# Moving the two operands of the matmuls to other SBUF offsets in a two-branch graph kernel

## The chip, the cores and the metric

The kernel runs on one core of one Trainium2 chip. The metric is the device time of one execution in microseconds (us). TensorE (PE) multiplies, ScalarE (ACT) and VectorE (DVE) prepare operands and take results out of PSUM, SyncE (SP) issues most loads. A matmul has two operands in SBUF: the stationary one (128x128, loaded by a LDWEIGHTS that the profile lists as PEld) and the streamed one (128x512 here).

## The reference

There are 4096 nodes with 128 features, one adjacency matrix of 4096x4096, and two branches that share it: one on the layer-normed input `x`, one on a second feature matrix `x2`.

```python
def conv(x, a, eps, W, b):
    ax = a @ x
    h = ax + (1.0 + eps[0]) * ax
    for i in range(3):
        h = relu(h @ W[i].T + b[i])
    return h

h = maximum(layernorm(x), 0.0)
out1 = conv(h, adj, eps1, W1, b1)
out2 = conv(x2, adj, eps2, W2, b2)
y = x + concatenate((out1, out2), axis=1) @ Wm.T + bm
```

All inputs are float32.

## The kernel before

**Splitting.** Every float32 operand is split into a rounded part (`_hi`, type fp32r) and a rest (`_lo`), and a product is the sum of three: hi x hi, hi x lo, lo x hi. ACT writes `adj_hi`, DVE subtracts it from `adj_raw` to get `adj_lo`; the same goes for the features (`feat_hi`, `feat_lo`), the weights (`w_hi`, `w_lo`) and the activations of the small layers (`act_hi`, `act_lo`).

**Tiling.** The output is made in 8 groups of 512 nodes. For a group, adjacency comes in 8 tiles of 4 blocks, a tile being 128x2048 float32 (1 MB), in a ring of 4 buffers. In `add_blocks` (L586) each block of 128 source nodes gives, for each branch, three matmuls of 128x512: `feat_hi` and `feat_lo` against `adj_hi`, then `feat_hi` against `adj_lo`. That is 24 matmuls for a tile, 192 for a group and 1536 in all. The features are the stationary side (a block is 0x200 bytes of a partition), the adjacency is the streamed side (a block is 0x800 bytes of a partition).

**Layers.** A finished group goes through three layers of both branches and a merge. These are done between tiles of the next group: `layer` and `merge` call `product` (L676), 6 matmuls each, with `w_hi` or `w_lo` stationary and `act_hi` or `act_lo` streamed. A group has four such bursts of six: 24 matmuls. The last group ends differently: its x2 branch has three bursts of three at L676, and its last products are float32 matmuls of 256 columns (L732, L737, L753) on `w_raw` and `act_full`, each of which stands as two records in the profile.

**Order.** It is written out by hand. Semaphores tell PE when a tile's `adj_hi` and `adj_lo` are there (`adj_hi_done`, `adj_lo_done`), and ACT and DVE when a ring buffer is free (`tile_used`). The first two groups share the features' preparation: groups 0 and 1 are aggregated together for the first three tiles.

**Where tensors lie.** SBUF tensors are given addresses in the order in which the kernel names them: `sb(...)` calls, each starting at the next multiple of 32 bytes. The first, `adj_raw`, is at 0x4080 of each partition. In the built program this gives:

| tensor | before | above a multiple of 0x800 | after | above a multiple of 0x800 |
|---|---|---|---|---|
| adj_raw, adj_hi, adj_lo (streamed) | 0x4080, 0xc080, 0x14080 | 0x80 | the same | 0x80 |
| feat_hi, feat_lo (stationary) | 0x1c080, 0x24080 | 0x80 | 0x20180, 0x28180 | 0x180 |
| w_raw, w_hi, w_lo (stationary) | 0x302a0, 0x312a0, 0x322a0 | 0x2a0 | 0x30180, 0x31180, 0x32180 | 0x180 |
| act_hi, act_lo, act_full (streamed) | 0x33720, 0x34720, 0x35720 | 0x720 | 0x1c080, 0x1d080, 0x1e080 | 0x80 |
| x2_raw, x_raw | 0x2c080, 0x2e080 | 0x80 | 0x33180, 0x35180 | 0x180 |

Block kb of the features lies kb x 0x200 above the start of its branch, and weight matrix i lies i x 0x200 above the start of its tensor. A streamed operand of 512 columns is always 0x800 bytes long and begins at its tensor's offset.

Of the kernel before, what the change touches and what calls it, by code (L numbers as in the profile page):

```python
# [17 lines left out]
F32R = mybir.dt.float32r  # L18
# [3 lines left out]
P = 128  # L22
ROWS = 512
# [3 lines left out]
LAYERS = 3  # L27
# [5 lines left out]
def gnn_kernel(nc, adj_tiles, adj_first, adj_next, x, x2, x_t, weights_t, biases, eps, out_t):  # L33
# [4 lines left out]
    MATS = 2 * LAYERS + 2  # L38
# [11 lines left out]
    with ExitStack() as ctx:  # L50
        def sb(name, shape, dt=F32):
            return ctx.enter_context(nc.sbuf_tensor(name, shape, dt))
# [9 lines left out]
        adj_hi = sb("adj_hi", [P, RING, TILE_COLS], F32R)  # L62
        adj_lo = sb("adj_lo", [P, RING, TILE_COLS], F32R)

        feat_hi = sb("feat_hi", [P, 2, KBS * P], F32R)
        feat_lo = sb("feat_lo", [P, 2, KBS * P], F32R)
        x2_raw = sb("x2_raw", [P, STAGE, CHUNK])
        x_raw = sb("x_raw", [P, STAGE, CHUNK])
        stats = sb("stats", [P, BATCH_COLS, 6])
        mean_var = sb("mean_var", [P, BATCH_COLS, 2])  # L70
        variance = sb("variance", [P, BATCH_COLS])
# [4 lines left out]
        rstd = sb("rstd", [P, 2, BATCH_COLS])  # L76
        shift = sb("shift", [P, 2, BATCH_COLS])

        w_raw = sb("w_raw", [P, MATS * P])
        w_hi = sb("w_hi", [P, MATS * P], F32R)  # L80
        w_lo = sb("w_lo", [P, MATS * P], F32R)

        warm = sb("warm", [P, ROWS], mybir.dt.bfloat16)
        act_scratch = sb("act_scratch", [P, 2])

        bias = sb("bias", [P, 2 * LAYERS + 1])
        eps_sb = sb("eps_sb", [P, 2])
        agg_scale = sb("agg_scale", [P, 2])

        act_hi = sb("act_hi", [P, 2, ROWS], F32R)  # L90
        act_lo = sb("act_lo", [P, 2, ROWS], F32R)
        act_full = sb("act_full", [P, 2, ROWS])
        h_full = act_full
        x_res = sb("x_res", [P, ROWS])
        y_sb = sb("y_sb", [P, ROWS])

        acc = [bank("acc_x2"), bank("acc_h")]
        layer_ps = [[bank(f"layer_ps{i}{b}") for b in (X2, H)] for i in range(2)]
# [693 lines left out]
```

## Time and profile before

| what | value |
|---|---|
| median of 3 runs | 407.08 us (406.98 to 407.24) |
| the profiled execution | 407.35 us |
| its span, first to last instruction | 405.6 us |
| PE busy | 400.7 us, 99% of the span |
| PE loading weights (beside the matmuls) | 326.3 us, 80% |
| DVE busy | 241.2 us, 59% |
| ACT busy | 184.9 us, 46% |
| granted TensorE clock | 0.999 of full speed |

The busy time of PE counts a matmul from its start to its modelled end, and neighbours overlap, so it doesn't tell how near the matmuls stand to each other. That is read from start times: the chain that ended last lists PE's work in pieces, with a count of matmuls and a length for each piece, and length by count is the distance from one matmul's start to the next one's, called pitch below.

### The profile page before, as it was taken

The page shows a single profiled execution, that of the slowest core. Times are in us where ns is not written, and L with a number is a line of the kernel's source. Part 1 is how long each engine was busy: PE and PEld are TensorE (multiplying, and loading weights), DVE is VectorE, ACT ScalarE, POOL GpSimd, SP SyncE. Part 2 cuts the span into 40 slices and gives each one's busy share as a digit, 9 for nine tenths or more (in the row PEclk, how much of TensorE's full clock was granted, in tenths as well). Part 3 has the DMA queues.
Part 4 walks back from the last instruction along what each step waited for, and adds up shares of the span by engine and source line. Part 5 has one row for each costly group of instructions (what it writes and reads, how often), then busy time and mean ns, then how long its engine had stood idle before and what let it go on. Part 6 is the DMA issues. An engine that isn't in the chain of part 4 may idle for free.

```text
span 405.6 us, 4694 instructions
## 1 busy us (share of the span) xinstructions
PE 400.7 (99%) x1745; PEld 326.3 (80%) x1745; DVE 241.2 (59%) x318; ACT 184.9 (46%) x187; POOL 0.2 (0%) x4
## 2 busy tenths in 40 slices
PE   8999999999999999999999999999999999999997
PEld 3888888888888888888888888888888888888884
DVE  5999865675666526755367535657266562846533
ACT  6879875244355142541623416335163441536212
POOL 0000000000000000000000000000000000000000
PEclk9999999999999999999999999999999999999999
DMA  8997874724652817338172582635625455440100
GB/s 297 418 408 299 294 278 165 305 104 155 230 181 108 287 75 284 130 118 295 61 301 104 172 293 61 250 115 219 235 103 207 162 200 206 120 194 0 53 2 27
DMA packets 15132, 76.19 MB, mean 188 GB/s; under 512 B 1936, under 2 KB 2192, under 8 KB 7312
## 3 DMA queue, kind: packets, MB, share of 16 engines
q1 hardware_dynamic: 12240, 71.18, 47.5%
q10 hardware_dynamic: 2880, 4.86, 3.6%
q8 instruction: 7, 0.11, 0.1%
q14 instruction: 5, 0.04, 0.0%
HBM read 73.93 MB, written 2.10 MB: 187 GB/s over the span
## 4 chain that ended last, share of the span: by engine, by line
PE 97%; DMA 1%; DVE 0%; SPq 0%; ACT 0%; DVEq 0%; issue 0%
PE acc_x L586 38%; PE acc_h L586 38%; PE layer_ps L586 9%; PE layer_ps L676 8%; PE merge_ps L676 2%; PE layer_ps L618 1%; DMA adj_raw<-adj_first 1%; PE layer_ps L732 1%; ACT adj_hi L247 0%; DVE act_full L567 0%; DVE y_sb L572 0%; PE merge_ps L753 0%; PE spare_ps L737 0%; PE merge_ps L737 0%; PE acc_x L732 0%; SPq L188 0%
## 5 line engine op out<-in xcount | busy, mean ns | idle before, releaser
L403 DVE TENSOR_TENSOR adj_lo<-adj_raw,adj_hi 128x2048 fp32r<-128x2048 f32 x48 | 109.4, 2289 | 61.0 <-ACT adj_hi L237 61.0
L237 ACT ACTIVATE adj_hi<-adj_raw 128x2048 fp32r<-128x2048 f32 x48 | 90.4, 1909 | 27.4 <-issue 25.0
L586 PE MATMUL acc_x<-adj_hi,feat_hi 128*128 128x512 f32 x224 | 87.5, 390 | 0.0
L586 PE MATMUL acc_x<-adj_hi,feat_lo 128*128 128x512 f32 x224 | 87.3, 390 | 0.0
L586 PE MATMUL acc_h<-adj_hi,feat_hi 128*128 128x512 f32 x224 | 87.2, 389 | 0.0
L586 PE MATMUL acc_h<-adj_hi,feat_lo 128*128 128x512 f32 x224 | 87.2, 389 | 0.0
L288 ACT ACTIVATE act_full<-layer_ps,bias 128x512 f32<-128x512 f32 x42 | 28.9, 689 | 101.6 <-PE layer_ps L676 101.4
L586 PE MATMUL acc_h<-adj_lo,feat_hi 128*128 128x512 f32 x224 | 60.1, 390 | 0.0
L586 PE MATMUL acc_x<-adj_lo,feat_hi 128*128 128x512 f32 x224 | 60.0, 389 | 0.0
L410 DVE CAST act_hi<-act_full 128x512 fp32r<-128x512 f32 x56 | 23.7, 423 | 54.8 <-ACT act_full L288 54.8
L586 PEld LDWEIGHTS acc_x<-adj_hi,feat_hi 128*128 128x128 f32 x224 | 42.0, 188 | 9.2
L586 PEld LDWEIGHTS acc_x<-adj_hi,feat_lo 128*128 128x128 f32 x224 | 42.1, 188 | 9.1
L586 PEld LDWEIGHTS acc_h<-adj_hi,feat_hi 128*128 128x128 f32 x224 | 42.1, 188 | 8.8
L586 PEld LDWEIGHTS acc_h<-adj_hi,feat_lo 128*128 128x128 f32 x224 | 42.0, 188 | 8.7
L586 PEld LDWEIGHTS acc_x<-adj_lo,feat_hi 128*128 128x128 f32 x224 | 42.0, 188 | 8.7
L586 PEld LDWEIGHTS acc_h<-adj_lo,feat_hi 128*128 128x128 f32 x224 | 42.0, 188 | 8.7
L430 DVE TENSOR_TENSOR adj_lo<-adj_raw,adj_hi 128x2048 fp32r<-128x2048 f32 (+2 forms) x21 | 37.0, 1779 | 9.9 <-ACT adj_hi L247 9.9
L412 DVE TENSOR_TENSOR act_lo<-act_full,act_hi 128x512 fp32r<-128x512 f32 x56 | 38.8, 692 | 1.9
L247 ACT ACTIVATE adj_hi<-adj_raw 128x2048 fp32r<-128x2048 f32 (+2 forms) x21 | 31.3, 1502 | 4.8 <-issue 2.4
L283 ACT ACTIVATE act_full<-acc_x,agg_scale 128x512 f32<-128x512 f32 x6 | 4.1, 690 | 46.7 <-PE acc_x L586 46.7
L586 PE MATMUL layer_ps<-adj_hi,feat_hi 128*128 128x512 f32 x56 | 21.8, 389 | 0.0
L586 PE MATMUL layer_ps<-adj_hi,feat_lo 128*128 128x512 f32 x56 | 21.8, 389 | 0.0
(75 smaller groups left out, 251.1 us busy)
## 6 DMA issues: line engine op xcount, KB each, us to landing
adj_raw<-adj_tiles SPq DMA_DIRECT2D x61, 1024.0 KB, 4.8
x_raw<-x SPq DMA_DIRECT2D x15, 256.0 KB, 7.0
adj_raw<-adj_next SPq DMA_DIRECT2D x4, 512.0 KB, 7.2
x_res<-x_t ACTq DMA_DIRECT2D x8, 256.0 KB, 3.3
y_t<-y_sb ACTq DMA_DIRECT2D x7, 256.0 KB, 2.7
adj_raw<-adj_first SPq DMA_DIRECT2D x4, 256.0 KB, 4.8
w_raw<-weights_t ACTq DMA_DIRECT2D x1, 512.0 KB, 6.2
x_raw<-x ACTq DMA_DIRECT2D x1, 256.0 KB, 3.6
```

The lines of the kernel that those rows point to most:

```text
L237: act.activation(adj_hi[:, t % RING, :], adj_raw[:, t % RING, :], ACT.Copy).then_inc(adj_hi_done, 1)
L247: act.activation(adj_hi[:, s % RING, cols], adj_raw[:, s % RING, cols], ACT.Copy).then_inc(adj_hi_done if early is None else early_hi_done, 1)
L283: act.activation(act_full[:, b, :], banks[b][:, :], ACT.Copy, scale=agg_scale[:, b:b + 1]).then_inc(act_full_done, 1)
L288: act.activation(act_full[:, b, :], layer_ps[i % 2][b][:, :], ACT.Relu, bias=layer_bias(i, b)).then_inc(act_full_done, 1)
L403: dve.tensor_tensor(adj_lo[:, t % RING, :], adj_raw[:, t % RING, :], adj_hi[:, t % RING, :], ALU.subtract).then_inc(adj_lo_done, 1)
L410: dve.tensor_copy(act_hi[:, b, :], act_full[:, b, :]).then_inc(act_hi_done, 1)
L412: dve.tensor_tensor(act_lo[:, b, :], act_full[:, b, :], act_hi[:, b, :], ALU.subtract).then_inc(act_lo_done, 1)
L430: dve.tensor_tensor(adj_lo[:, s % RING, cols], adj_raw[:, s % RING, cols], adj_hi[:, s % RING, cols], ALU.subtract).then_inc(adj_lo_done i ...
L586: mm = pe.matmul(banks[b][:, :], feat[:, b, kb * P:(kb + 1) * P], rows, start=(kb == 0 and not lo_tile and feat is feat_hi), stop=(kb == K ...
L618: mm = pe.matmul(first_acc[b][:, :], feat[:, b, kb * P:(kb + 1) * P], adj[:, 0, kb * ROWS:(kb + 1) * ROWS], start=(kb == 0 and feat is fea ...
L676: mm = pe.matmul(out, w, a, start=(n == 0), stop=(n == len(parts) - 1))
L732: pe.matmul(tail_layer_ps[i % 2][half], mat(w_raw, layer_mat(i, H)), act_full[:, H, cols], start=True, stop=True).then_inc(tail_h_layer_do ...
```

## The change

Only the order of the `sb(...)` calls changes, and one unused tensor of 256 bytes a partition, `feat_offset`, is put ahead of the features. The activations, the residual and the output buffer now lie behind the adjacency, then come the 256 bytes, the features and the weights, and then everything else. The addresses before and after are in the table above. Every engine has the same instructions in the same order, with the same waits; only addresses in them differ.

```diff
         adj_hi = sb("adj_hi", [P, RING, TILE_COLS], F32R)
         adj_lo = sb("adj_lo", [P, RING, TILE_COLS], F32R)
 
+        act_hi = sb("act_hi", [P, 2, ROWS], F32R)
+        act_lo = sb("act_lo", [P, 2, ROWS], F32R)
+        act_full = sb("act_full", [P, 2, ROWS])
+        h_full = act_full
+        x_res = sb("x_res", [P, ROWS])
+        y_sb = sb("y_sb", [P, ROWS])
+        feat_offset = sb("feat_offset", [P, 64])
+
         feat_hi = sb("feat_hi", [P, 2, KBS * P], F32R)
         feat_lo = sb("feat_lo", [P, 2, KBS * P], F32R)
+        w_raw = sb("w_raw", [P, MATS * P])
+        w_hi = sb("w_hi", [P, MATS * P], F32R)
+        w_lo = sb("w_lo", [P, MATS * P], F32R)
+
         x2_raw = sb("x2_raw", [P, STAGE, CHUNK])
         x_raw = sb("x_raw", [P, STAGE, CHUNK])
+
+        warm = sb("warm", [P, ROWS], mybir.dt.bfloat16)
+        act_scratch = sb("act_scratch", [P, 2])
+
+        bias = sb("bias", [P, 2 * LAYERS + 1])
+        eps_sb = sb("eps_sb", [P, 2])
+        agg_scale = sb("agg_scale", [P, 2])
+
         stats = sb("stats", [P, BATCH_COLS, 6])
...
-        w_raw = sb("w_raw", [P, MATS * P])
-        w_hi = sb("w_hi", [P, MATS * P], F32R)
-        w_lo = sb("w_lo", [P, MATS * P], F32R)
-
-        warm = sb("warm", [P, ROWS], mybir.dt.bfloat16)
-        act_scratch = sb("act_scratch", [P, 2])
-
-        bias = sb("bias", [P, 2 * LAYERS + 1])
-        eps_sb = sb("eps_sb", [P, 2])
-        agg_scale = sb("agg_scale", [P, 2])
-
-        act_hi = sb("act_hi", [P, 2, ROWS], F32R)
-        act_lo = sb("act_lo", [P, 2, ROWS], F32R)
-        act_full = sb("act_full", [P, 2, ROWS])
-        h_full = act_full
-        x_res = sb("x_res", [P, ROWS])
-        y_sb = sb("y_sb", [P, ROWS])
```

## Rows read from the trace of the kernel before

**Rows 1.** The page: busy time, the slices of PE and its clock, the chain.
```profile
PE 400.7 (99%) x1745; PEld 326.3 (80%) x1745; DVE 241.2 (59%) x318; ACT 184.9 (46%) x187; POOL 0.2 (0%) x4
PE   8999999999999999999999999999999999999997
PEclk9999999999999999999999999999999999999999
PE 97%; DMA 1%; DVE 0%; SPq 0%; ACT 0%; DVEq 0%; issue 0%
```

**Rows 2.** The chain, a stretch of adjacency alone: start us, length us, what, count.
```profile
34.82 2.72 PE acc_x L586 x12
37.54 2.72 PE acc_h L586 x12
40.26 27.20 PE layer_ps L586 x120
```

**Rows 3.** The chain through one whole group, with its four bursts of six.
```profile
133.25 2.74 PE acc_x L586 x12
135.99 2.72 PE acc_h L586 x12
...
157.75 2.73 PE acc_h L586 x12
160.48 1.40 PE layer_ps L676 x6
161.88 2.74 PE acc_x L586 x12
...
182.48 2.74 PE acc_x L586 x12
```

**Rows 4.** The chain in the last group, where bursts have three matmuls.
```profile
384.85 2.73 PE acc_h L586 x12
387.57 0.70 PE layer_ps L676 x3
388.27 2.76 PE acc_h L586 x12
391.03 0.70 PE layer_ps L676 x3
391.72 5.48 PE acc_h L586 x24
397.20 0.70 PE layer_ps L676 x3
...
400.61 0.86 PE layer_ps L732 x4
```

**Rows 5.** Matmul groups from 98.60 to 98.90, at a burst's start: busy us, mean ns.
```profile
L586 PE MATMUL acc_h<-adj_lo,feat_hi 128*128 128x512 f32 x2 | 0.6, 393 | 0.0
L676 PE MATMUL merge_ps<-act_hi,w_hi 128*128 128x512 f32 x1 | 0.4, 392 | 0.0
```

**Rows 6.** The page's groups: adjacency matmuls, and the loads beside them.
```profile
L586 PE MATMUL acc_h<-adj_hi,feat_hi 128*128 128x512 f32 x224 | 87.2, 389 | 0.0
L586 PEld LDWEIGHTS acc_h<-adj_hi,feat_hi 128*128 128x128 f32 x224 | 42.1, 188 | 8.8
```

**Rows 7.** Timeline of PE's matmuls, early stage: start us, us, what.
```profile
9.27 0.40 PE L618 MATMUL layer_ps<-adj_lo,feat_hi 128*128 128x512 f32 x1
9.59 0.73 PE L618 MATMUL layer_ps<-adj_hi,feat_hi 128*128 128x512 f32 x2
```

**Rows 8.** Busy time by stretch: PE, PEld, DVE, ACT, POOL, clock, DMA share, GB/s.
```profile
10.00:20.00 10.00, 10.00 (x46) 8.26 (x45) 9.68 (x28) 8.10 (x12) 0.00 (x0) 1.00 1.04 417
20.00:50.00 30.00, 30.00 (x134) 24.86 (x133) 27.67 (x78) 24.62 (x41) 0.00 (x0) 1.00 0.87 338
150.00:200.00 50.00, 50.00 (x221) 41.19 (x220) 28.09 (x26) 20.82 (x18) 0.00 (x0) 1.00 0.49 178
```

## The prediction, made before the result was known

> **What bounds the kernel now.** I read the page first. PE is busy for 99% of the span, is full in every slice but the first and the last, runs at its higher clock level (2.4 GHz) throughout, and holds 97% of the chain that ended last [rows 1]. Nothing but PE's own pace can move the time by more than a per cent or so, and a faster DVE, ACT or DMA would buy nothing. The busy share can't say how good that pace is, so the second view is the chain itself, in order of time. A stretch of 120 adjacency matmuls takes 27.20 us, and pieces of 12 take 2.72 [rows 2]: a pitch of 27.20/120 = 226.67 ns. That pitch holds whether `feat_hi` or `feat_lo` is loaded, `adj_hi` or `adj_lo` streamed, and in whichever bank the sum is. The third thing to see is where the pitch is not 226.67 ns. A burst of six layer matmuls takes 1.40 us, which is 233 ns each, the 12 matmuls ahead of it 2.73 us and the 12 behind it 2.74 [rows 3]. The three-matmul bursts of the last group take 0.70 (233 ns each), and the 12 behind the first of them 2.76, which is 230 ns each [rows 4]. The float32 products at the very end stand 0.86/4 = 215 ns from one record to the next [rows 4].
>
> **What the change moves.** No instruction, wait, byte or queue is added, removed or moved; ACT, DVE and the DMA queues do the same work at other addresses. Nothing in the trace lets me price their new addresses, and they have room: DVE is busy for 28.09 us of 50 and ACT for 20.82 in the middle of the kernel [rows 8]. In the first 50 us it is closer (DVE 9.68 of 10 us, then 27.67 of 30, DMA share 1.04, then 0.87 [rows 8]), so a slower DVE would show there first; I take zero. What remains are two effects on PE, with these terms.
>
> **Term 1, the bursts.** Before, layer matmuls mix offsets: `act_*` at 0x720, `w_*` at 0x2a0, and at both ends of a burst these meet `adj_*` and `feat_*` at 0x80. After, all that is streamed lies at 0x80 and all that is stationary at 0x180 plus a multiple of 0x200. So a layer matmul is to SBUF what an adjacency matmul is, and I expect it to keep the adjacency's pitch. That addresses are the cause is an inference, from what changes at a burst: bank, buffer, hi or lo and a semaphore's wait change between adjacency tiles too, and cost nothing there [rows 2]. The nearest look at one matmul is the start of a burst. Of the last two `adj_lo` matmuls, the first has the load of a feature block beside it and lasts 389 ns as in [rows 6]; their mean is 393, so the last, with the load of a weight matrix beside it, lasts 2 x 393 - 389 = 397 [rows 5]. The same streamed tensor, another stationary one beside it, 8 ns more. The gain: from one group's piece at 133.25 to the same piece at 182.48 are 49.23 us, with 192 + 24 = 216 matmuls [rows 3]. At 226.67 ns these would take 48.96 us. The excess is 0.27 us a group, or 0.07 for each of its four bursts (0.01 ahead of it, 0.04 in it, 0.02 behind it). Groups 0 to 6 have four bursts each, so 7 x 0.27 = 1.89 us. The last group has three bursts of three. Around the first the pieces of 12, 3 and 12 take 2.73, 0.70 and 2.76 instead of 2.72, 0.68 and 2.72, which is 0.07 too long; around the second 0.02 and, in the piece of 24, 0.04; in the third 0.02 [rows 4]. By rounded rows that is 0.15; I take 0.11, since a row is good to 0.01 only. Sum: -2.0 us, all on the path, because PE never waits there. Bounds: none of it, if something other than the address disturbs the bursts, and about -2.1.
>
> **Term 2, the adjacency's own pitch.** 1536 matmuls carry it, so 1 ns of pitch is 1.54 us. Here only the distance between the two operands changes: features at 0x180 instead of 0x80, the adjacency where it was. The trace shows four distances in the same stretch, since feature blocks lie 0x200 apart and the streamed block always begins at 0x80: 0, 0x200, 0x400 and 0x600, all in the 226.67 of [rows 2]. So a shift by 0x200 costs nothing. A shift by 0x100 isn't in the trace. Its bounds are the layer matmuls at 233.3 ns (+6.7 ns, +10.2 us) on one side, and the 215 ns of the float32 records on the other (-11.7 ns, -17.9 us) [rows 3, 4]. I take zero. The shifts that cost something (weights under adjacency are 0x220 off, weights under activations -0x480) aren't multiples of 0x100, and those that cost nothing are; a shift by 0x100 is nearer to the latter. A second reason against a gain: the `adj_lo` matmul at 9.27 stands alone, the next one and its load beginning at 9.59 [rows 7], 0.32 us later. It lasts 0.40 us, not less than the 389 ns of a matmul with a load beside it [rows 6]. If the running load were what stretches the stream, the lone one should be shorter.
>
> The sum is made on the profiled execution: span 405.6 - 2.0 = 403.6, time 407.35 - 2.0 = 405.35. That execution is 0.27 above the median of 407.08, which gives **405.1 us**.
>
> **A rule of the Trainium skill.** The row shows an `adj_lo` matmul at 389 ns with one load beside it and 397 with another [rows 5, 6]. The Trainium skill, "SBUF — State Buffer", section "Who interferes with whom", says that TensorE has two independent read ports, one for the moving operand and one for LDWEIGHTS, and that "PE and ACT never wait on anyone". By that rule no address of either operand could matter and the sum would be zero instead of -2.0; the 8 ns speak against it, though they don't show what the cause is.
>
> **The rivals.** *Nothing happens (D).* The bursts are disturbed by the change of tensor or by the wait ahead of them, not by low address bits. For it: adjacency matmuls early in the kernel, at the old offsets alone, are uneven too behind a wait, as are those behind a burst [rows 3]. Against it: waits at tile edges disturb nothing. Time 407.1. This is also what the rule above gives.
>
> *The distance of 0x100 is a bad one (C, slower).* Place: every adjacency matmul. If the old distance of 0 is what lets both reads run in step and any that isn't a multiple of 0x200 breaks this, all run as the layers do. Every pairing in the trace that isn't of the 0x200 family is slower, which speaks for it. Price: 1536 x 6.7 ns = +10.2 us, and term 1 is gone, since the layers stay at 233 ns: 417.3. At the 230 ns of the piece behind the three-matmul burst [rows 4] it would be 1536 x 3.3 = +5.1, so 412. It decides from a pitch of 226.67 + 2.0/1.536 = 228.0 ns on, where it has used up term 1.
>
> *The distance of 0 is a bad one (B, much faster).* The two reads now begin at the same offset and collide for 11 ns in each matmul, and apart they don't. All matmuls of 512 columns then stand at the 215 ns of the last records: 1536 x 11.7 = 17.9 us, and 177 layer matmuls x 18.3 = 3.2 us, together 21.1. Of this some 2 us are lost in the first 50 us, where DVE at 27.67 of 30 can't feed a PE that is 5% faster for long and DMA is full from 10 to 20 us [rows 8]: 388. Against it are the lone matmul and that those 215 ns belong to 256 columns of another type, at other distances. The Trainium skill, "TensorE: Matmul & The Clock Gate", section "Back-to-back issue gap", gives N / 2.4 + 2.5 ns between starts, 216 ns for 512 columns, where rows here show 226.67; it doesn't say that operands or their addresses change this.
>
> **How the numbers follow.** Forecast (bursts quiet, adjacency unchanged; 405.0 to 406.0) 0.50; nothing (407.1) 0.12; slower by C (409 to 418) 0.24; faster by B (388 to 396) 0.14. Predicted time 405.1. The range leaves out B and the end of C, some 2 in 10: 404.8 to 417.3; the forecast's own is 404.8 to 406.3. A measurement tells about 0.2% (0.8 us) from no change. Faster by more: 0.50 + 0.14 = 0.64. Within: 0.12. Slower: 0.24.
>
> **What would show it.** Right: in the chain after, pieces of six at L676 take 1.36 us instead of 1.40, pieces of 12 on both sides of them 2.72, a group 48.96, and 120 adjacency matmuls still 27.20. D: 1.40 and 2.74 stay. C: the piece of 120 takes up to 28.0. B: about 25.8, with DVE or DMA named as releasers of PE before 50 us. The loads would stay at 188 ns [rows 6] in the first two. What makes the prediction wrong above all is the one distance that the trace doesn't hold: a single ns in the adjacency's pitch is three quarters of term 1.

## The result and the profile after

The changed kernel takes 404.96 us (median of 6 runs, 404.77 to 405.46) against 407.05 for the kernel before in the same job: a ratio of 0.9951, with a 95% interval of 0.9941 to 0.9961. The span of its profiled execution is 403.7 us, 1.9 less than before.

The first lines are the page's: busy time, PE's slices, its granted clock. They answer to [rows 1].

```profile
PE 398.3 (99%) x1745; PEld 326.1 (81%) x1745; DVE 241.2 (60%) x318; ACT 184.8 (46%) x187; POOL 0.2 (0%) x4
PE   7999999999999999999999999999999999999997
PEclk9999999999999999999999999999999999999999
```

Little is to be seen here: the same counts, the same full slices, the same clock level of 2.4 GHz, and DVE and ACT as busy in microseconds as before (241.2 and 184.8). The chain that ended last (start us, length us, what, count) shows it. First the stretch of adjacency alone, as in [rows 2], then one whole group, as in [rows 3], then the last group, as in [rows 4].

```profile
40.34 27.20 PE layer_ps L589 x120
...
132.82 2.72 PE acc_x L589 x12
135.54 2.72 PE acc_h L589 x12
...
157.30 2.72 PE acc_h L589 x12
160.02 1.36 PE layer_ps L679 x6
161.38 2.72 PE acc_x L589 x12
...
181.78 2.72 PE acc_x L589 x12
...
385.78 0.68 PE layer_ps L679 x3
386.46 2.72 PE acc_h L589 x12
389.18 0.68 PE layer_ps L679 x3
389.86 5.44 PE acc_h L589 x24
395.30 0.68 PE layer_ps L679 x3
395.98 0.61 PE layer_ps L735 x2
```

Two things stand there. The adjacency alone is unchanged, 27.20 us for 120 matmuls. Around a burst all pieces now have the adjacency's pitch: 1.36 instead of 1.40, 2.72 instead of 2.73 ahead and 2.74 behind, 0.68 instead of 0.70. A group takes 181.78 - 132.82 = 48.96 us instead of 49.23. From the start of the 120 matmuls (40.34) to the end of the last burst (395.98) it is 355.64 us; before, by 40.26 in [rows 2] and 397.20 + 0.70 in [rows 4], 357.64. So 2.00 us went there, and 0.08 came back ahead of 40 us, where the first piece of the adjacency landed 0.07 us later than before.

The same matmuls one by one, as [rows 5] shows them at a burst's start (busy us, mean ns):

```profile
L589 PE MATMUL acc_h<-adj_lo,feat_hi 128*128 128x512 f32 x2 | 0.6, 389 | 0.0
L679 PE MATMUL merge_ps<-act_hi,w_hi 128*128 128x512 f32 x1 | 0.4, 389 | 0.0
```

The mean of the last two `adj_lo` matmuls was 393 ns, from which the one with a weight load beside it came to 397. Now all are 389.

### The profile page after: what moved, and what is told of

The parts are those of the page before. It is cut to its first block, busy times and chain, and to the rows that moved or that the text cites. A ratio compares the mean times of both kernels' runs of the same rounds, so it can differ in the third digit from the quotient of the medians.

```text
span 403.7 us, 4694 instructions
## 1 busy us (share of the span) xinstructions
PE 398.3 (99%) x1745; PEld 326.1 (81%) x1745; DVE 241.2 (60%) x318; ACT 184.8 (46%) x187; POOL 0.2 (0%) x4
## 4 chain that ended last, share of the span: by engine, by line
PE 97%; DMA 1%; DVE 0%; SPq 0%; ACT 0%; DVEq 0%; issue 0%
PE acc_h L589 38%; PE acc_x L589 38%; PE layer_ps L589 9%; PE layer_ps L679 8%; PE merge_ps L679 2%; PE layer_ps L621 1%; DMA adj_raw<-adj_first 1%; PE layer_ps L735 1%; ACT adj_hi L250 0%; DVE act_full L570 0%; DVE y_sb L575 0%; PE merge_ps L756 0%; PE acc_x L735 0%; PE spare_ps L740 0%; PE merge_ps L740 0%; SPq L191 0%
```

## Experiments

My theory: a burst loses time because the low address bits of its operands differ from the adjacency's and the features', in either operand. The rivals: only one side matters; the shift of the features by 0x100 is what does it; nothing of it hangs on addresses. The theory leaves open what distances between the two sides do to the adjacency itself, where 1536 matmuls would pay.

**Activations moved alone.** The kernel before, with one unused tensor.

```diff
+        act_offset = sb("act_offset", [P, 88])
         act_hi = sb("act_hi", [P, 2, ROWS], F32R)
```

> The kernel before with one edit: an unused tensor of 352 bytes ahead of act_hi, which puts the activations at 0x80 above a multiple of 0x800 like the adjacency; the weights stay at 0x2a0, features and adjacency at 0x80. Theory (either operand at an odd offset disturbs a burst): the burst stays disturbed by the weight loads, six layer matmuls still above 1.36 us, between 1.38 and 1.41; time 406 to 407.1. Rival 'the streamed side alone decides': bursts 1.36, time 405.1. Rival 'only the features' shift by 0x100 brought the gain': 1.40, 407.05.

Measured: 406.44 us, ratio 0.9985 (0.9970 to 1.0000). The chain through one group, the same columns:

```profile
132.75 2.72 PE acc_x L587 x12
...
157.23 2.73 PE acc_h L587 x12
159.96 1.39 PE layer_ps L677 x6
161.35 2.72 PE acc_x L587 x12
...
181.90 2.72 PE acc_x L587 x12
```

The matmuls behind a burst are back at 2.72, those ahead and in it are not. A group takes 49.15 us; of its excess of 0.27 us 0.19 is left. This is a third of the change's gain, and within what the theory allows (1.38 to 1.41 us, 406 to 407.1). The interval of the times reaches 1.0000; it is the chain that shows the gain. The streamed side alone is out, since the burst still takes 1.40. The features' shift can't be all of it, since no feature moved here; whether it does anything is asked by the kernel with distance 0 below.

**Weights moved alone.**

```diff
+        w_offset = sb("w_offset", [P, 56])
         w_raw = sb("w_raw", [P, MATS * P])
...
+        act_offset = sb("act_offset", [P, 456])
         act_hi = sb("act_hi", [P, 2, ROWS], F32R)
```

> The kernel before with two unused tensors (224 bytes ahead of w_raw, 1824 bytes ahead of act_hi): the weights at 0x380, which is 0x180 and a multiple of 0x200, the activations at 0x720 as before. Theory: the matmul ahead of the burst, which streams adj_lo beside a weight load, falls from 397 to 389 ns, the rest of the burst stays disturbed; six matmuls 1.37 to 1.41 us, time 406 to 407.1. Rival 'the loads alone decide': bursts 1.36, time 405.1. Rival 'a burst is disturbed by the change of tensor or the wait': 397 ns and 1.40 us stay.

Measured: 407.62 us, ratio 1.0011 (0.9998 to 1.0025). The groups at a burst's start, then the chain around a burst:

```profile
L588 PE MATMUL acc_h<-adj_lo,feat_hi 128*128 128x512 f32 x2 | 0.6, 389 | 0.0
L678 PE MATMUL merge_ps<-act_hi,w_hi 128*128 128x512 f32 x1 | 0.4, 397 | 0.0
...
157.87 2.72 PE acc_h L588 x12
160.59 1.40 PE layer_ps L678 x6
161.99 2.76 PE acc_x L588 x12
```

The disturbance moves by one matmul, as expected: the last `adj_lo` beside a weight load is quiet, and the next, the first to stream an activation, takes 397. So a load at a good distance beside the adjacency costs nothing although tensor, bank and wait change there; the third rival falls. The time misses the expected 406 to 407.1 by 0.5 us on the slow side, and by its interval it isn't told from no change. The chain shows where the gain went: the matmuls behind a burst take 2.76 instead of the 2.74 of [rows 3], and eat what the weights won. Why they do wasn't found.

**Distance 0.** The changed kernel without its 256 bytes.

```diff
-        feat_offset = sb("feat_offset", [P, 64])
```

> The changed kernel without its 256 unused bytes (feat_offset): features and weights at 0x80 like the adjacency and the activations. Theory: the shift by 0x100 does nothing, since it is enough that layers and aggregation have the same offsets; bursts 1.36 us, 120 adjacency matmuls 27.20 us, time 405.0, within 0.1% of the changed kernel. Rival 'the shift by 0x100 is what quiets the bursts': 1.38 to 1.40 us around the bursts, 406 to 407.1.

Measured: 405.14 us, ratio 0.9946 (0.9927 to 0.9965), the same as the change within the interval.

```profile
156.99 2.72 PE acc_h L588 x12
159.71 1.36 PE layer_ps L678 x6
161.07 2.72 PE acc_x L588 x12
```

The 256 bytes do nothing. The change is the common offset of layers and aggregation.

**Other distances between the two sides.** Five kernels change only the size of `feat_offset` in the changed kernel; features and weights move against adjacency and activations.

```diff
-        feat_offset = sb("feat_offset", [P, 64])
+        feat_offset = sb("feat_offset", [P, 8])
```

That is 32 bytes; 16, 24, 32 and 48 elements in the others.

> The changed kernel with feat_offset of 32 bytes instead of 256: features and weights at 0xa0, adjacency and activations at 0x80. Theory (what counts is the distance of the two operands in the low address bits, and 0x20 is a bad one, as weights at 0x220 from the adjacency were): all adjacency matmuls rise to between 230 and 235 ns, 120 of them take 27.6 to 28.2 us, time 410 to 419. Rival 'only a change of offsets from one matmul to the next disturbs, a constant distance doesn't': 27.20 us, time 405.0.

> The changed kernel with feat_offset of 64 bytes: the stationary side 0x40 from the streamed one. Theory A (only whole multiples of 0x80 or more are good distances): a pitch above 226.67 ns, as at 0x20 where it is 233.3; 120 adjacency matmuls 27.6 to 28.2 us, time 411 to 419. Theory B (multiples of 0x40 suffice): 27.20 us, 405.0.

> The changed kernel with feat_offset of 96 bytes: distance 0x60. Under A and B alike a bad distance: 27.6 to 28.2 us for 120 matmuls, 411 to 419. If instead only 0x20 itself is bad, 27.20 us and 405.0.

> The changed kernel with feat_offset of 128 bytes: distance 0x80. If the good distances are multiples of 0x80: 27.20 us for 120 matmuls and 405.0. If they are multiples of 0x100: above 27.2, and 409 to 417. Activations and weights were a multiple of 0x80 apart in the kernel before (-0x480) and disturbed, which speaks for the latter or for the change of offsets along the way.

> The changed kernel with feat_offset of 192 bytes: distance 0xc0. If good distances are the multiples of 0x100, it is like 0x40 and 0x80: 27.9 to 28.1 us for 120 matmuls, 413 to 418. If 0xc0 is good: 27.20 and 405.0.

The pieces of 120 adjacency matmuls, in this order 0x20, 0x40, 0x60, 0x80, 0xc0:

```profile
40.65 28.00 PE layer_ps L589 x120
```

```profile
41.33 28.00 PE layer_ps L589 x120
```

```profile
40.87 28.11 PE layer_ps L589 x120
```

```profile
40.57 27.88 PE layer_ps L589 x120
```

```profile
40.40 27.47 PE layer_ps L589 x120
```

| distance | pitch in that piece, ns | time, us |
|---|---|---|
| 0 | 226.67 | 405.14 |
| 0x20 | 233.3 | 416.31 |
| 0x40 | 233.3 | 416.79 |
| 0x60 | 234.3 | 417.91 |
| 0x80 | 232.3 | 414.68 |
| 0xc0 | 228.9 | 408.86 |
| 0x100 (the change) | 226.67 | 404.96 |

Here a constant distance slows every matmul, without any change of offsets along the way; the rival that only a change disturbs is out. The loads beside them keep their 188 ns of [rows 6]; the row is from 0x20:

```profile
L589 PEld LDWEIGHTS acc_h<-adj_hi,feat_hi 128*128 128x128 f32 x224 | 42.1, 188 | 10.3
```

The good distances among those tried are 0 and 0x100, and since the feature blocks lie 0x200 apart, these two kernels together hold all multiples of 0x100 from 0 to 0x700. At 0x20 PE's pieces are even and long, 2.80 for the adjacency and 1.40 for a burst:

```profile
161.05 2.80 PE acc_h L589 x12
163.85 1.40 PE layer_ps L679 x6
165.25 2.80 PE acc_x L589 x12
```

The 1.40 is what a burst took in the kernel before. For 0xc0 I had expected 413 to 418 if it was bad. It is bad, but by 2.2 ns only. One of its four executions took 416.53 us, the other three 408.72 to 408.99; the long one has no trace.

The two halves of the change can be read again with this table. In the kernel before, weights under adjacency were 0x20 above a multiple of 0x100, weights under activations 0x80, and features under activations 0x60. Moving the activations made only the last of these pairs good, and only the matmuls behind a burst became quiet. Moving the weights made only the first good, and only the matmul ahead of it did.

**All tensors 0x20 higher.**

```diff
+        all_offset = sb("all_offset", [P, 8])
         adj_raw = sb("adj_raw", [P, RING, TILE_COLS])
```

> The changed kernel with an unused tensor of 32 bytes ahead of adj_raw: every tensor 0x20 higher, adjacency and activations at 0xa0, features and weights at 0x1a0. Theory (the distance of the two sides counts, not where they are): 27.20 us for 120 matmuls, bursts 1.36, time 405.0. Rival (each operand must start at a multiple of 0x40 or 0x80 by itself): 27.6 to 28.2 us, 411 to 419.

Measured: 404.93 us, equal to the change, with the same pieces:

```profile
39.82 27.20 PE layer_ps L590 x120
```

So a place 0x20 higher for both operands costs nothing, where 0x20 between them cost 11 us. It is the distance that counts, and the rival is out.

**16 bytes more.** All stationary tensors are 64 elements longer and used from the fifth on.

```diff
-        feat_hi = sb("feat_hi", [P, 2, KBS * P], F32R)
+        feat_hi = sb("feat_hi", [P, 2, KBS * P + 64], F32R)[:, :, 4:KBS * P + 4]
```

The same is done to `feat_lo`, `w_raw`, `w_hi` and `w_lo`. The added length also moves the second branch and the later tensors by multiples of 0x100, so every stationary operand lies 0x10 above a multiple of 0x100.

> The changed kernel with features and weights 16 bytes further (their tensors 64 floats longer, slices from the fifth float on): distance 0x110. Theory (any distance off a multiple of 0x100 is bad): 27.6 to 28.2 us for 120 matmuls, 411 to 419. Rival 'under 0x20 the distance is as good as 0': 27.20, 405.0. A distance better than 0, which would give a faster kernel, would show as under 27.20.

Inconclusive. One execution took 416.06 us, the other 405.18, with the same program. The profile is of the long one, and has the pitch of a bad distance, 28.00/120 = 233.3 ns:

```profile
40.51 28.00 PE layer_ps L589 x120
```

At this distance both outcomes seem possible. What decides between them wasn't found, and the short one has no trace.

**Fewer streamed columns.** It asks what the 226.67 ns consist of. Block 0 keeps its 512 columns; of every other block the last 12 (or 40) nodes of a group are left out, so the result is incomplete.

```diff
-                    rows = (adj_lo if lo_tile else adj_hi)[:, slot, col:col + ROWS]
+                    size = ROWS if kb == 0 else 500
+                    rows = (adj_lo if lo_tile else adj_hi)[:, slot, col:col + size]
...
-                        mm = pe.matmul(banks[b][:, :], feat[:, b, kb * P:(kb + 1) * P], rows,
+                        mm = pe.matmul(banks[b][:, 0:size], feat[:, b, kb * P:(kb + 1) * P], rows,
```

> The changed kernel with 500 instead of 512 streamed columns in all adjacency matmuls at L589 but those of block 0, so the last 12 nodes of a group get only block 0's part. It asks what the 226.67 ns are made of. If each matmul costs its columns and a constant (13.33 ns over 512/2.4), the pitch is 221.7 ns, 120 matmuls 26.6 us, time about 397.5. If matmuls start in step with a period of 13.33 ns, of which 226.67 is 17, the pitch falls to 16 periods, 213.3 ns, 120 matmuls 25.6 us, time 385 to 388.

> The same with 472 columns. Columns and a constant: 210.0 ns, 120 matmuls 25.2 us, time 380 to 384. In step with the period: 15 periods, 200.0 ns, 24.0 us, time 365 to 375 (the first 50 us may be bound by DVE and DMA).

Measured: 402.32 us with 500 columns, 386.3 with 472. From the chain of each:

```profile
40.21 27.20 PE layer_ps L590 x120
...
134.94 2.68 PE acc_h L590 x12
...
156.48 2.72 PE acc_h L590 x12
159.20 1.39 PE layer_ps L680 x6
160.59 2.68 PE acc_x L590 x12
...
165.95 1.36 PE layer_ps L680 x6
```

```profile
38.66 25.60 PE layer_ps L590 x120
...
158.76 1.39 PE layer_ps L680 x6
160.15 2.55 PE acc_x L590 x12
```

Both expectations missed. With 472 columns the pitch is 25.60/120 = 213.3 ns where columns and a constant gave 210.0 and the period gave 200.0. The constant is refuted: what stands above columns / 2.4 is 13.3 ns at 512 columns, 16.7 at 472, and at 500, by the two pitches that follow, 18.3 or 15.0.

With 500 columns the same matmuls have two steady pitches. From 18 to 78 us it is 226.67, not a nanosecond less than with 512. Behind the first burst of each group it is 2.68/12 = 223.3, and it stays so for some 36 us, until the tile with the 512-column matmuls of block 0; from there it is 2.72 a piece again, up to the next group's first burst. So the same instructions hold either pitch, and pass from one to the other where 512-column matmuls come between them. The period is not borne out either: 226.67 and 213.33 are 17 and 16 times 13.33 ns, but 223.3 is 16.75 times it.

The bursts, whose matmuls still have 512 columns and the same good distance, take 1.36 here in 21 of 28 cases and 1.39 in the 7 where the pitch passes from 226.67 to 223.3. With 472 columns all 28 take 1.39. Equal distances alone don't always make a burst quiet. A mix of column lengths disturbs it too, by 0.03 us, and why wasn't found.

## Why the prediction was right

**The bound.** PE's own pace, read as length by count in the chain, was the whole story; no engine's share of the span moved by a full point (two of them are rounded up in the page). DVE's 241.2 us in both kernels bear out the zero for the other engines' addresses.

**Term 1.** -2.0 us was worked out from the 0.27 us of excess in each group and the bursts of the last group; the trace after has -2.00 between the same two points, and the medians differ by 2.09. Of the 2.00, 1.87 fell ahead of the last group's bursts and 0.13 in them; the prediction had 1.89 and 0.11, where the 0.11 was a choice below the 0.15 of its rows. The forecast for the pieces (1.36, 2.72, 48.96) came out to the hundredth. The inference behind it, that addresses disturb a burst and not the change of tensor or the wait, was argued from one pair of rows. It is now shown, by the weights moved alone and by the distances. The experiments add how the gain is shared: the activations moved alone give a third of it, the weights moved alone nothing, and only both together the rest.

**Term 2.** Zero was right, and the piece of 120 still takes 27.20 us. Of its two reasons the first holds: what costs is off the multiples of 0x100, at every distance tried below 0x100 but 0. The trace of before did not show that, it only didn't speak against it, and no row of it held a distance of 0x100. That 0x100 is one of the good ones was in part luck, as the chance of 0.24 for the slower rival said. The gain didn't need it either, since distance 0 gives the same. The second reason can't carry much. In the timeline after, two matmuls stand alone, an `adj_lo` early, with the next start 0.36 us later, and an `act_lo` near the end, followed by 0.29 us without a start (start us, us, what):

```profile
9.32 0.40 PE L621 MATMUL layer_ps<-adj_lo,feat_hi 128*128 128x512 f32 x1
9.68 0.73 PE L621 MATMUL layer_ps<-adj_hi,feat_hi 128*128 128x512 f32 x2
...
395.59 0.39 PE L679 MATMUL layer_ps<-act_lo,w_hi 128*128 128x512 f32 x1
395.88 0.92 PE L735 MATMUL layer_ps<-act_full,w_raw 128*128 128x256 f32 x3
```

Their lengths in ns, and last the length that the same `act_lo` matmul had in the kernel before:

```profile
L621 PE MATMUL layer_ps<-adj_lo,feat_hi 128*128 128x512 f32 x1 | 0.4, 397 | 0.0
L679 PE MATMUL layer_ps<-act_lo,w_hi 128*128 128x512 f32 x1 | 0.4, 388 | 0.0
L676 PE MATMUL layer_ps<-act_lo,w_hi 128*128 128x512 f32 x1 | 0.4, 401 | 0.0
```

A lone matmul has no fixed length: 388 to 401 ns, against 389 for one with a load beside it. None is clearly shorter, so the reason isn't refuted, but such a spread can't tell what a load costs. The end of a matmul is also modelled in the profile, where its start is not.

**Rival C, slower.** It was wrong for 0x100 and right for its neighbours. Its price of 417.3 us, from the layers' 233.3 ns, is about what 0x20 to 0x60 cost (416.3 to 417.9). Its turning point was a pitch of 228.0 ns; 0xc0 with 228.9 lies just over it and takes 408.86, slower than before. A quarter was a fair chance for a distance that no row showed.

**Rival D, nothing, and the rule with it.** Bursts and adjacency both answer to addresses. By the Trainium skill's "SBUF — State Buffer", section "Who interferes with whom", PE's two read ports are independent and PE never waits on anyone. At a distance of 0x20, with every instruction, engine and wait as in the changed kernel, PE's pitch rises from 226.67 to 233.3 ns and the kernel by 11.4 us. The measurement decides: the two operands of PE's own stream are not independent in time. That it is the load running beside a matmul that disturbs it is the likely reading and isn't shown. The `act_lo` matmul above took 401 ns in the kernel before and 388 after, though in both no load begins beside it for over a quarter of a microsecond; a load running beside it can't be what made that difference.

**Rival B, much faster.** No distance tried gave less than 226.67 ns at 512 columns, and the 213.33 ns at 472 columns are 0.452 ns a column against 0.443. The formula that the prediction set beside this rival, from the Trainium skill's "TensorE: Matmul & The Clock Gate", section "Back-to-back issue gap", is given there for an isolated matmul, so its 216 ns were no measure for a stream. No version faster than the changed kernel was found.

**Open.** What makes 0x100 good and 0x80 bad, why 0x110 (and perhaps 0xc0) has two outcomes, and what lets 500 columns hold either of two pitches. These may be one question; no run asks it. Distances of 0xa0, 0xe0 and above 0x110, and a stream without any load beside it, weren't tried.

## What to carry to other kernels

Where matmuls of the type fp32r with 512 columns run back to back, each with its own load, as here, read the pitch from the chain (length by count) and compare stages: a stage whose pitch differs from its neighbour's with the same shape may have its operands at another distance. Keep the streamed and the stationary tensors a multiple of 0x100 bytes apart, in all stages that alternate on PE, and look at it again after any small tensor is put between the large ones; here 32 bytes would have cost 2.8% of the kernel. Try neighbouring offsets and take several executions of each before calling one good. A step of 0x20 from a good distance cost 11 us here, and a distance that isn't good can look good once: the kernel at 0x110 took 405.18 us in one of two executions.

## What the runs showed that I had not expected

With 500 columns the same matmuls run at 226.67 or at 223.3 ns, for tens of microseconds each, and pass from one to the other where 512-column matmuls come between; in the first of the two, twelve columns fewer bought nothing. The order over the distances isn't the one by nearness to 0: 0xc0 costs 2.2 ns a matmul, 0x80 5.7, 0x20 and 0x40 6.7, 0x60 7.6. And one program, at 0x110, took 405.18 us once and 416.06 once with the same full clock in its records.
